# Attention and mixture of experts on one core: the softmax's division moved to ScalarE, RoPE's sine product to VectorE

**Profile.** The page is one execution under the profiler, slowest core; times in us unless marked ns, Lnnn a source line. Parts: engine busy times, 40 slices in busy tenths (PEclk is TensorE's granted clock), DMA queues, the critical chain, the costliest instruction groups (busy, mean ns, idle before and its releaser), DMA issues.

```text
span 1115.3 us, 15845 instructions
## 1 busy us (share of the span) xinstructions
PE 990.5 (89%) x5260; PEld 787.4 (71%) x5260; DVE 895.8 (80%) x1645; ACT 608.8 (55%) x1166; POOL 574.0 (51%) x274
## 2 busy tenths in 40 slices
PE   3899999999999999999999999999999989798650
PEld 2677787788778887887788878877888768664330
DVE  4899888988898889888988898889888868831215
ACT  3555666566656665666566656665666555221213
POOL 4466556555656555655655565556555510162533
PEclk9999999999999999999999999999999998898875
DMA  5041000000000000000000000000000008048527
GB/s 206 1 172 41 11 1 10 19 9 0 10 19 9 0 9 19 9 0 9 19 9 0 9 19 9 0 9 0 0 0 0 1 27 283 10 136 229 154 29 229
DMA packets 23341, 48.18 MB, mean 43 GB/s; under 512 B 4113, under 2 KB 14353, under 8 KB 22801
## 3 DMA queue, kind: packets, MB, share of 16 engines
q1 hardware_dynamic: 20240, 43.37, 11.8%
q0 software_dynamic: 3072, 4.46, 2.2%
HBM read 36.94 MB, written 10.88 MB: 43 GB/s over the span
## 4 chain that ended last, share of the span: by engine, by line
PE 49%; DVE 31%; DMA 8%; ACT 5%; issue 5%; POOL 1%; SPq 0%; ACTq 0%; DVEq 0%; POOLq 0%
DVE prob L869 11%; PE ps_s L385 11%; PE ps_t L395 8%; PE ps_qk L335 8%; DMA sums<-ey,add_row 7%; PE ps_o L406 7%; PE ps_vy L352 7%; PE ps_vy L374 7%; DVE pT_lo L873 4%; DVE v_lo L873 4%; DVE neg_max L860 3%; ACT v_hi L695 3%; DVE inv_sum L865 1%; POOL xg L1309 1%; DMA acc<-in_xT 1%
## 5 line engine op out<-in xcount | busy, mean ns | idle before, releaser
L1235 POOL TENSOR_TENSOR qk_rot<-qk_rot,rope 128x1024 f32<-128x1024 f32 x62 | 150.5, 2427 | 244.9 <-ACT qk_rot L689 244.9
L669 ACT ACTIVATE prob<-ps_s,neg_max 128x512 f32<-128x512 f32 x256 | 177.3, 693 | 134.1 <-DVE neg_max L860 133.4
L869 DVE TENSOR_SCALAR prob<-prob,inv_sum 128x512 f32<-128x512 f32 x256 | 224.4, 877 | 0.1
L680 ACT CAST pT_hi<-ps_t 128x512 fp32r<-128x512 f32 x256 | 150.8, 589 | 86.0 <-PE ps_t L395 44.8
L1231 POOL TENSOR_TENSOR qk_lo<-qk_rot,qk_hi 128x1024 fp32r<-128x1024 f32 x62 | 149.9, 2417 | 79.3 <-DVE qk_hi L891 79.3
L873 DVE TENSOR_TENSOR pT_lo<-ps_t,pT_hi 128x512 fp32r<-128x512 f32 x256 | 174.2, 681 | 13.7 <-ACT pT_hi L680 13.4
L860 DVE TENSOR_REDUCE neg_max<-ps_s 128x1 f32<-128x512 f32 x256 | 174.9, 684 | 11.7 <-PE ps_s L385 11.6
L395 PE MATMUL ps_t<-consts,prob 128*128 128x128 f32 x1024 | 156.8, 276 | 22.4 <-DVE prob L869 21.4
L395 PEld LDWEIGHTS ps_t<-consts,prob 128*128 128x128 f32 x1024 | 120.3, 140 | 68.2 <-DVE prob L869 43.8
L1237 POOL TENSOR_TENSOR qk_rot<-qk_rot,qk_cos 128x1024 f32<-128x1024 f32 x62 | 149.2, 2406 | 4.9
L406 PE MATMUL ps_o<-pT_hi,v_lo 128*128 128x512 f32 x256 | 113.6, 444 | 11.4 <-DVE pT_lo L873 11.1
(11 more groups left out here) (200 smaller groups left out, 2038.5 us busy)
## 6 DMA issues: line engine op xcount, KB each, us to landing
wgu<-in_wgu SPq DMA_DIRECT2D x12, 704.0 KB
wd<-in_wd SPq DMA_DIRECT2D x16, 352.0 KB
sums<-x SPq DMA_DIRECT2D x3, 1408.0 KB, 9.8
wqk_raw<-in_wqk SPq DMA_DIRECT2D x8, 512.0 KB, 3.3
routed<-sums SPq DMA_DIRECT2D x16, 256.0 KB, 5.9
acc<-in_wgu SPq DMA_DIRECT2D x4, 704.0 KB
acc<-in_xT SPq DMA_DIRECT2D x4, 512.0 KB, 10.5
wv_raw<-in_wv SPq DMA_DIRECT2D x8, 256.0 KB, 2.6
```

The lines of the kernel that those rows point to most:

```text
L669: nc.scalar.activation(prob[n % 2][:, i, :], ps_s[i % 2][:], ACT.Exp, bias=neg_max[:, n % 2, i:i + 1], accum_out=row_sum[:, n % 2, i:i + 1 ...
L680: nc.scalar.copy(pT[j % 2][0][:], ps_t[j % 2][:]).then_inc(pT_hi, 1)
L869: nc.vector.tensor_scalar(prob[n % 2][:, i, :], prob[n % 2][:, i, :], inv_sum[:, n % 2, i:i + 1], None, ALU.mult).then_inc(normed, 1)
L1235: nc.gpsimd.tensor_tensor(qk_rot[:], qk_rot[:], rope[:, 1], ALU.mult).then_inc(qk_sined, 1)
```

**Starting point.**

| what | value |
|---|---|
| median of 3 runs | 1119.9 us (1117.96 to 1120.22) |
| profiled execution, span | 1115.3 us |
| 100 to 840 us of it (attention): TensorE / VectorE / ScalarE / GpSimd busy | 709.4 / 662.9 / 452.8 / 422.4 of 740 us |
| granted TensorE clock in that stretch | 1.00 |
| one plain slot, from one `turn(0)` at 414.55 to the next at 427.96 us | 13.41 us |
| mean slot: 53 intervals of the ScalarE copies L687, first 100.5, last 833.5 us | 13.83 us |
| division L869, VectorE, 256 times | 224.4 us, mean 877 ns |
| low part of pT L873, VectorE, 256 times | 174.2 us, mean 681 ns |
| swapped copies L687 and L689, ScalarE | 1014 and 1008 ns, median of each |
| sine product L1235 and sum L1237, GpSimd | mean 2427 and 2406 ns |

**Reference program.**

```python
q = q * cos + rotate_half(q) * sin        # rotate_half(x) = concat(-x2, x1); k likewise
logits = einsum('bqhd,bkhd->bhqk', q, k) / sqrt(128)
attn = softmax(logits, axis=-1)
out = einsum('bhqk,bkhd->bqhd', attn, v)
x = layernorm(x + out.reshape(B, S, H * D) @ w_out.T)
x = layernorm(x + moe(x))
```

**Change tried.** ScalarE no longer copies the two halves of q and k out of PSUM in swapped places. VectorE multiplies each half of the PSUM tile by the sine and writes it to the other half's partitions, and GpSimd forms one difference where it did a product and a sum (the sine's sign is that of the source half now). The division of each block of probabilities by its row sum goes from VectorE to ScalarE. The order of both engines' slots is changed with it.

```diff
 # TensorE: project_qk, part 0
-                    await_(pe, qk_swapped, base + n)
+                    await_(pe, qk_sined, base + n)
 # ScalarE
+            def normalise(base, n, i):
+                act.wait_ge(inverted, base * QT + (n * QT + i + 1))
+                nc.scalar.activation(prob[n % 2][:, i, :], prob[n % 2][:, i, :], ACT.Copy,
+                                     scale=inv_sum[:, n % 2, i:i + 1]).then_inc(normed, 1)
-            def swap_qk(base, n, half):
-                if half == 0:
-                    act.wait_ge(qk_cosed, base + n + 1)
-                    await_(act, qk_lo, base + n)
-                    nc.scalar.copy(qk_rot[0:HALF, :, :], ps_qk[HALF:P, :, :])
-                else:
-                    nc.scalar.copy(qk_rot[HALF:P, :, :], ps_qk[0:HALF, :, :]).then_inc(qk_swapped, 1)
 # ScalarE's slot
+                if mixing:
+                    normalise(base, s - 1, 3)
                 if scoring:
                     exp(base, s, 0)
...
                 if scoring:
                     exp(base, s, 1)
+                    normalise(base, s, 0)
                 if mixing:
                     split_pT(base, s - 1, 1)
-                if projecting:
-                    swap_qk(base, s + 2, 0)
                 if scoring:
                     exp(base, s, 2)
+                    normalise(base, s, 1)
                 if mixing:
                     split_pT(base, s - 1, 2)
-                if projecting:
-                    swap_qk(base, s + 2, 1)
                 if there(base, v_head):
                     split_v(base, v_head, v_half)
+                if scoring:
+                    normalise(base, s, 2)
                 if mixing:
                     split_pT(base, s - 1, 3)
 # VectorE
+            def sin_qk(base, n, half):
+                if half == 0:
+                    await_(dve, qk_lo, base + n)
+                    nc.vector.tensor_tensor(qk_rot[0:HALF], ps_qk[HALF:P], rope[HALF:P, 1], ALU.mult)
+                else:
+                    nc.vector.tensor_tensor(qk_rot[HALF:P], ps_qk[0:HALF], rope[0:HALF, 1], ALU.mult).then_inc(qk_sined, 1)
 # VectorE's slot
                 if scoring:
                     row_max(base, s, 0)
-                if mixing:
-                    normalise(base, s - 1, 3)
...
                 if there(base, s + 2):
                     cos_qk(base, s + 2)
+                if there(base, s + 2):
+                    sin_qk(base, s + 2, 0)
                 if scoring:
                     row_max(base, s, 2)
                     invert(base, s, 0)
+                if there(base, s + 2):
+                    sin_qk(base, s + 2, 1)
                 if s % PER_PAIR == PER_PAIR - 3 and there(base, s + 3):
                     split_wqk(base, s + 3)
                 if mixing:
                     split_pT(base, s - 1, 1)
                 if scoring:
-                    normalise(base, s, 0)
+                    invert(base, s, 1)
                 if there(base, y_head):
                     add_y(base, y_head, y_half)
-                if scoring:
-                    invert(base, s, 1)
                 if s % PER_PAIR == 2 and there(base, s - 2):
                     split_wo(base, s - 2)
+                if mixing:
+                    split_pT(base, s - 1, 2)
                 if scoring:
                     invert(base, s, 2)
-                    normalise(base, s, 1)
-                if mixing:
-                    split_pT(base, s - 1, 2)
-                if scoring:
-                    normalise(base, s, 2)
                     row_max(base, s, 3)
 # GpSimd
             def rotate_qk(base, n):
-                pool.wait_ge(qk_swapped, base + n + 1)
-                nc.gpsimd.tensor_tensor(qk_rot[:], qk_rot[:], rope[:, 1], ALU.mult).then_inc(qk_sined, 1)
                 pool.wait_ge(qk_sined, base + n + 1)
-                nc.gpsimd.tensor_tensor(qk_rot[:], qk_rot[:], qk_cos[:], ALU.add).then_inc(qk_sum, 1)
+                nc.gpsimd.tensor_tensor(qk_rot[:], qk_cos[:], qk_rot[:], ALU.subtract).then_inc(qk_sum, 1)
```

More of the change, by code:

```diff
@@ L180, in layer @@
         qk_proj = sem("qk_proj")
-        qk_cosed, qk_swapped, qk_sined, qk_sum = sem("qk_cosed"), sem("qk_swapped"), sem("qk_sined"), sem("qk_sum")
+        qk_sined, qk_sum = sem("qk_sined"), sem("qk_sum")
         qk_hi, qk_lo = sem("qk_hi_s"), sem("qk_lo_s")
@@ L698, in slot @@
             def slot(base, s):
-                scoring, mixing, projecting = there(base, s), there(base, s - 1), there(base, s + 2)
+                scoring, mixing = there(base, s), there(base, s - 1)
                 v_head, v_half = half_at(s, -1)
+                if mixing:
+                    normalise(base, s - 1, 3)
                 if scoring:
@@ L758, in _ @@
             for b in range(1, B):
-                if b == B - 1:
-                    for half in range(2):
-                        swap_qk(0, 0, half)
                 act.wait_ge(x_in[b], 16)
@@ L765, in _ @@
             split_v(0, 0, 0)
-            for half in range(2):
-                swap_qk(0, 1, half)
             pipeline(act, 0, slot)
@@ L865, in invert @@
                 nc.vector.reciprocal(inv_sum[:, n % 2, i:i + 1], row_sum[:, n % 2, i:i + 1]).then_inc(inverted, 1)
[L867 to L870, removed]
             def rest(out, whole, hi):
@@ L885, in cos_qk @@
                 await_(dve, qk_sum, base + n)
-                nc.vector.tensor_tensor(qk_cos[:], ps_qk[:], rope[:, 0], ALU.mult).then_inc(qk_cosed, 1)
+                nc.vector.tensor_tensor(qk_cos[:], ps_qk[:], rope[:, 0], ALU.mult)
+            def sin_qk(base, n, half):
[4 more added lines that the diff above has]
+                    nc.vector.tensor_tensor(qk_rot[HALF:P], ps_qk[0:HALF], rope[0:HALF, 1], ALU.mult).then_inc(qk_sined, 1)
             def split_qk(base, n):
@@ L951, in slot @@
                 if scoring:
-                    normalise(base, s, 0)
+                    invert(base, s, 1)
                 if there(base, y_head):
                     add_y(base, y_head, y_half)
-                if scoring:
-                    invert(base, s, 1)
                 if s % PER_PAIR == 2 and there(base, s - 2):
                     split_wo(base, s - 2)
-                if scoring:
-                    invert(base, s, 2)
-                    normalise(base, s, 1)
                 if mixing:
@@ L964, in slot @@
                 if scoring:
-                    normalise(base, s, 2)
+                    invert(base, s, 2)
                     row_max(base, s, 3)
@@ L1032, in _ @@
                     split_v(0, 0, 0)
-                dve.wait_ge(qk_swapped, n + 1)
-                nc.vector.tensor_tensor(qk_rot[:], qk_rot[:], rope[:, 1], ALU.mult).then_inc(qk_sined, 1)
+                for half in range(2):
+                    sin_qk(0, n, half)
                 dve.wait_ge(qk_sined, n + 1)
-                nc.vector.tensor_tensor(qk_rot[:], qk_rot[:], qk_cos[:], ALU.add).then_inc(qk_sum, 1)
+                nc.vector.tensor_tensor(qk_rot[:], qk_cos[:], qk_rot[:], ALU.subtract).then_inc(qk_sum, 1)
                 split_qk(0, n)
```

**Outcome.** The edit cost 3.1% of the run time.

The changed kernel took 1153.19 us (median of 4 runs, 1147.75 to 1153.80) against 1118.93 us of the kernel before beside it: ratio 1.0308, 95% interval 1.0277 to 1.0339. It is slower by about 34 us. The profiled execution took 1153.51 us, its span is 1151.7 us.

What follows compares the result with a forecast made beforehand. In the attention TensorE was taken as nearly the bound, 709 of 740 us busy. Plain slots about +12 us, weight slots 13 us back and the start 2 us gained sum to -3 us: 1117 us, range 1099 to 1139.

Steps and rivals of the forecast that it cites:

- The removed wait: First transposes of each plain slot, waiting for VectorE's last division: about half a microsecond lost, which the change removes.
- The new wait: TensorE before the second probabilities-times-v group of each slot: 0.5 to 0.65 us with a restart; plain slots about +12 us.
- VectorE's path: From projection end through cosine, sines, maximum, reciprocal and low part of block 1: 4.8 us, near 5.0 with hand-overs.
- TensorE's cover: TensorE's work from 417.29 to 421.63, until the second probabilities-times-v group: 4.34 us to set against VectorE's operations.
- ScalarE's arm: ScalarE's division ahead of the high part: with hand-overs, it brings VectorE's 4.8 us to near 5.0.
- Weight slots: Slots where GpSimd's low parts stretch VectorE's divisions: cost some 20 us beyond plain ones, 13 of it gained back.
- The start: Beginning of the kernel, without ScalarE's copies: gives 2 us.
- The slower case that was named: ScalarE, waiting in order for four reciprocals, delays row maximum 1 through the o split: 14.1 us slots, 1137 us; slower 0.38.

**Why the prediction was wrong.**

The forecast was 1117 us, 3 us faster; the kernel took 1153.19 against 1118.93 us, 34 us slower, and above the range that was given.

**The main cause.** TensorE multiplies the probabilities with v in four groups a slot (`mix`), one for each block of 128 queries. In every slot it waits about 1.2 us at the second of them, for the low part of the transposed block 1, which VectorE makes out of a high part from ScalarE. Two things were placed ahead of that low part: on VectorE both sine products, which can't start before the q and k projection ends, and on ScalarE the division of block 0, which waits in order for a reciprocal that VectorE gives only behind the first sine product. With the second sine product alone moved behind, the kernel took 1149.94 us, with the high part alone moved ahead of the division 1153.13 us, and with both moves 1072.27 us. Each move alone brought next to nothing, as the other arm ended within 0.02 us of the first. About half of the wait, 0.59 us, is there because VectorE does not overlap the sine products and the operations around them, as it did the operations of the kernel before. All the work of the change is still there in that last kernel; so it is the order that cost 81 us against it, not the amount of work.

**The removed wait: right.** The transposes no longer wait for the last division, 14.2 us in 46 slots before and none after. Half a microsecond per plain slot did come free.

**The new wait: seen, its size missed. This is the step that failed.** The forecast put a new wait of 0.5 to 0.65 us at the second `mix` of each slot and plain slots at 13.6 to 13.75 us, and took the low end of these, +0.2 us, into its sum; the wait was 1.23 us and plain slots 14.26 us. The mechanism was seen, and the term for it mis-sized. The new wait and a slower restart behind it (0.34 instead of 0.24 us to the next matmul), less the 0.44 us of the removed wait, come close to the 0.85 us by which plain slots grew. Two parts of the term were wrong:

- VectorE's path, from the cosine's start to the end of the low part, was summed to 4.77 us with the spacings of the kernel before: 1.14 us from the cosine to its successor, 0.60 behind a maximum, 0.07 behind a reciprocal. It measured 5.33 us (418.00 to 423.33), with spacings of 1.23, 1.24, 0.72, 0.20 and 1.25. A product that writes to other partitions than it reads takes no longer itself (1.22 us), but neither it nor its neighbours overlap. In a kernel that leaves out the exchange of the halves, so that the products stay in their partitions, and that has the high part moved ahead of the division, the path measured 4.74 us, almost the sum. There the wait was 0.64 us (from 423.26 + 0.23 to 424.13) and plain slots took 13.67 us, both as forecast, and the kernel took 1118.24 us, 35 us under the 1153.13 us of the one with that move alone: this part is as large as the whole slowdown, once ScalarE's arm is out of the way.
- TensorE's cover, from the end of the projection to its readiness for the second `mix`, was read as 4.34 us, 417.29 to 421.63, in a slot before. The second time was misread: it is the end of the score's last matmul, and the next matmul starts ahead of that end. From the timeline before:

```profile
421.47 0.40 PE L406 MATMUL ps_o<-pT_hi,v_lo 128*128 128x512 f32 x1
```

So the cover was 4.18 us (417.29 to 421.47), and it stayed so: 4.20 us after (417.96 to 422.16). With a path of 5.33 and 0.10 us of hand-overs this gives the wait of 1.23 us.

**ScalarE's arm: taken for some tenths of a microsecond on top, in truth as long as VectorE's.** The forecast added the division ahead of the high part and the hand-overs to VectorE's 4.8 us, to near 5.0. In the trace the high part ended at 422.59 and the second sine product at 422.61 us: not a small addition, but a second bound of the same length.

**Weight slots: right in kind, larger than was said.** In the slots in which weights are split too, a gain of 13 us was forecast. Before, GpSimd's low part of the weights ran beside VectorE's divisions there, and so did its sine product and sum, which came behind it (436.15 to 441.05). From the timeline before, the slot with the wqk copy:

```profile
433.74 2.26 DVE L869 TENSOR_SCALAR prob<-prob,inv_sum 128x512 f32<-128x512 f32 x1
...
433.30 2.41 POOL L1231 TENSOR_TENSOR wqk_lo<-wqk_raw,wqk_hi 128x1024 fp32r<-128x1024 f32 x1 [2.31 <-DVE wqk_hi L910]
...
436.65 0.39 PE L352 MATMUL ps_vy<-wv_hi,x_lo 128*128 128x256 f32 x1 [0.89 <-DVE acc L904]
439.46 0.50 PE L406 MATMUL ps_o<-pT_hi,v_lo 128*128 128x512 f32 x1 [0.69 <-DVE pT_lo L873]
443.18 0.51 PE L406 MATMUL ps_o<-pT_hi,v_lo 128*128 128x512 f32 x1 [0.67 <-DVE pT_lo L873]
```

Three divisions took 2.26, 2.11 and 2.00 us there instead of 0.48, and TensorE lost 2.25 us in three waits. After, the same slot has one wait of 1.66 us, 0.60 more than a plain one. The mean slot lay 0.40 us above a plain one before and 0.07 after; over 59 slots that is 19 us gained.

**The start: wrong in sign.** 2 us were to come from the missing copies. The first cosine to the fifth took 42.54 us before (15.51 to 58.05) and 45.58 after (14.08 to 59.66): 3 us lost. TensorE waited 2.5 us for a low part there (14 to 60 us), where it had waited 0.3, and 5.6 us for the second sine product, where it had waited 3.5 us for a copy; its other waits there fell from 7.3 to 3.7 us, so the cause of these 3 us stays open.

**The slower case that was named: right side, wrong place.** It had ScalarE's high part of the attention's output (the o split) hold up the second row maximum: slots of 14.1 us, 1137 us. By the forecast's own terms such slots make more, 0.69 us in 62 slots less 13 and 2, or 1148 us; so the range ended too low for the case that it named. VectorE does wait for the o split, but it waits 41.0 us (100 to 800 us) in the kernel of 1072.27 us too, where TensorE hardly waits. The cosine that opens the long path starts 0.04 us after the projection's last matmul ends (417.96 and 418.00), so the o split does not lengthen that path.

The measured parts add up: plain slots +0.85 us each (14.26 - 13.41), 50 us over 59 slots, less 19 us in weight slots, is 31 us; 3 us at the start, and 3.5 us from the last cosine to the last output projection (40.24 us before, 43.73 after; not looked into) make 38, less 1.4 us by which the first cosine came earlier: 36, and the two profiled spans differ by 36.4 us.

**What to carry to other kernels.**

When work moves to an engine, ask not how busy it is but what stands behind the work in that engine's order, and who waits for that: here VectorE had 25 us less to do and the kernel lost 34. Where two arms meet before one operation, one experiment per arm can show nothing for both; try them together before a suspect is let go. Spacings of operations hold only between the same kinds of neighbours: sum whole durations where a new kind comes in.

**What the runs showed of the hardware.**

VectorE starts an operation before the one ahead has ended: 1.14 us behind a cosine of 1.23. Around a product that reads partitions 64 to 127 and writes 0 to 63, or the other way, this is lost, and also for operations that do not cross partitions themselves: the reciprocal behind the maximum started 0.03 us after its end, where the kernel before had it begin 0.08 us ahead of it. With both moves the first reciprocal has a maximum ahead of it and a low part behind it, neither of which crosses, and it still started 0.03 us after the maximum's end (429.15 + 0.69 to 429.87), while the low part began 0.08 us before the reciprocal's end. So not only the crossing product and the operations next to it are held back. On the path to the low part of block 1 this cost 0.59 us (5.33 - 4.74).

The Trainium skill, page VectorE: DVE Perf Modes, section Two Vector instructions with no wait between them, states that an operation is held until all earlier ones have finished when one of its inputs starts in another group of 32 partitions than the first input that the last operation to read that memory took from it, or its output in another than the last one written there; this last operation need not be the one just ahead. The trace agrees in each of the five gaps, the reciprocal's included: it reads SBUF from partition 0 where the last SBUF input, the sine's, began at 64. Each of the five operations started 0.00 to 0.04 us after the end of the one ahead, and 0.08 us before it when the products stayed in place.

A division of 128x512 on VectorE took 0.48 us alone and 1.55 or 2.26 us while GpSimd worked on 128x1024, in the kernel before. The Trainium skill, page GPSIMD Engine Reference, section 1. Specifications, has GpSimd's SBUF interfaces shared with VectorE, with contention for some of VectorE's operations; the trace agrees for this one. On ScalarE the same division took 0.72 to 0.73 us, all 256 times.
